# A fused attention and FP4 feed-forward kernel: the order of its last stage, and a down projection whose last piece has full height

## The edit

Four things move inside the last stage, and one piece of work grows:

- At the head of a turn TensorE turns x first and writes it to the gate banks, which need only silu to be done; both halves of the projection follow. Gate's matmuls no longer wait for the product and the first sum; only up's do.
- VectorE's rounding of x moves from ahead of its tile 2 work to the end of tile 1, and GpSimd's last step of x from tile 2 to tile 1.
- The last norm goes from GpSimd (tile 1) to ScalarE (tile 2), and the bias on GpSimd from tile 0 to tile 2.
- The sixth piece of the down projection uses all 128 rows and not 64. The rows that are added hold zeros: the h side is padded with them already, and the weight's rows are filled once.

```diff
+                            if k == len(MOVES) - 1:
+                                dve.memset(env["wdT"][IREST:, IT - 1], 0.0).then_inc(env["w_ready"], 1)
...
                 def turn_xq(m):
                     pe.wait_ge(xq_ready, m + 1)
-                    wait(pe, x3_ready, TT * within(m, -1))
+                    wait(pe, silu_ready, TT * m)
                     wait(pe, xqT_ready, KH * m)
                     for f in range(KH):
                         for t in range(TT):
-                            mm = pe.transpose(psum[:, MIX + f, t * P:(t + 1) * P],
+                            mm = pe.transpose(psum[:, GATE + f, t * P:(t + 1) * P],
...
                 def gate_up(m, t):
                     if t == 0:
                         pe.wait_ge(xqT_ready, KH * (m + 1))
-                        pe.wait_ge(x1_ready, 2 * within(m, 2))
-                    wait(pe, h_ready, TT * m + t)
+                    wait(pe, silu_ready, TT * m + t)
                     for bank, w in ((GATE, wgT), (UP, wuT)):
+                        if bank == UP:
+                            wait(pe, h_ready, TT * m + t)
+                            if t == 0:
+                                pe.wait_ge(x1_ready, 2 * within(m, 2))
...
                 def down(m, t):
                     pe.wait_ge(hT_ready, TT * m + t + 1)
-                    if t < 2:
-                        pe.wait_ge(xqT_ready, KH * within(m, 2))
-                        wait(pe, x3_ready, TT * m)
-                    else:
-                        pe.wait_ge(x3_ready, TT * m + t - 1)
+                    wait(pe, x3_ready, TT * m + t - 1)
                     for k in range(IT):
-                        rows = P if k < IT - 1 else IREST
-                        mm = pe.matmul(psum[:, MIX + t % 2, 0:H], hT[0:rows, t % 2, k * P:(k + 1) * P], wdT[0:rows, k],
+                        mm = pe.matmul(psum[:, MIX + t % 2, 0:H], hT[:, t % 2, k * P:(k + 1) * P], wdT[:, k],
...
                 def body(n, half, q):                      # TensorE
-                    if has(n, 2) and not done(n):
-                        project_out(n + 2, 0)
                     if has(n, 1):
                         turn_xq(n + 1)
                     if has(n, 2) and not done(n):
+                        project_out(n + 2, 0)
                         project_out(n + 2, 1)
...
+                def last_norm(n, half):                    # ScalarE
+                    wait_apart(act, factors_ready, n + 1 + FIRST + 1, fence)
+                    for t in range(TT):
+                        act.activation(x3[:, half, t:t + 1], x3[:, half, t:t + 1], ACT.Identity,
+                                       bias=nmr[:, TT + t:TT + t + 1], scale=rstd[:, TT + t:TT + t + 1]
+                                       ).then_inc(out_ready, 1)
...
                             take_hT(n, t)
+                        if has(n, -1) and t == 2:
+                            last_norm(n - 1, 1 - half)
                         if has(n, 1) and t:
                             size_h(n + 1, t - 1)
...
-                        if has(n, -1) and t == 1:          # GpSimd
-                            last_norm(n - 1, 1 - half)
-                        if has(n, 2) and t == 2:
+                        if has(n, 2) and t == 1:
                             quantised_x(n + 2)
-                        if has(n, 3) and t == 0:
+                        if has(n, 3) and t == 2:
                             add_bias(n + 3, 1 - half, (n + 3) // 2 if isinstance(n, int) else q + 1 + half)
...
-                        if has(n, 2) and t == 2:           # VectorE
-                            grid_x(n + 2)
                         if has(n, 1) and 0 < t < TT - 1:
                             grid_h(n + 1, t - 1)
                         if has(n):
                             second_sum(n, t, half, q)
                             if t:
                                 output_moments(n, t - 1, half)
+                        if has(n, 2) and t == 1:
+                            grid_x(n + 2)
```

More of the change, by code:

```diff
@@ L1564, in take_xqT @@
                         wait(act, gu_ps, TT * m)
-                        act.activation(xqT[:, f], psum[:, MIX + f], ACT.Copy).then_inc(xqT_ready, 1)
+                        act.activation(xqT[:, f], psum[:, GATE + f], ACT.Copy).then_inc(xqT_ready, 1)
                 def take_hT(m, t):
@@ L1619, in _ @@
             def _(pool):
-                fence = sem("pool_fence3")
                 def add_bias(m, half, q):
@@ L1662, in quantised_h @@
                                        ).then_inc(hq_ready, 1)
[L1664 to L1669, removed]
                 def body(n, half, q):
```

## What the kernel has to compute

```python
BLOCK = 16
def fp4_quant_dequant(x):                 # per block of 16 values
    scale = max(max(abs(block)) / 6.0, 1e-12)
    xn = block / scale                    # rounded to the FP4 grid, times scale
    ...
def fp4_linear(x, w):
    return einsum('bsk,nk->bsn', fp4_quant_dequant(x), fp4_quant_dequant(w))

x = _layernorm(x + (attention(x) @ w_out.T + b_out) * 0.1)
gate = fp4_linear(x, w_gate)              # 256 -> 704
y = fp4_linear(x, w_up)                   # 256 -> 704
h = silu(gate) * y
x = _layernorm(x + fp4_linear(h, w_down)) # 704 -> 256
```

## The kernel as it stood

| | before |
|---|---|
| median of 3 runs | 1800.53 us |
| profiled execution, its time / its span | 1803.8 / 1802.0 us |
| TensorE matmul (PE) busy | 1713.2 us, 95% |
| VectorE (DVE) busy | 1490.3 us, 83% |
| ScalarE (ACT) busy | 956.4 us, 53% |
| GpSimd (POOL) busy | 616.1 us, 34% |
| PE busy in 1400 to 1500 us of the span | 98.33 us |
| GpSimd busy in 1400 to 1500 us of the span | 56.39 us |

### One profiled run, no edit

How to read it: one execution, slowest core, us unless ns; L and a number is a source line. 1 busy time by engine, 2 the same in 40 slices (tenths; PEclk the granted TensorE clock), 3 DMA queues, 4 the chain that set the end, 5 groups by cost and what they waited for, 6 DMA issues and landing times. The chain is left out here.

```text
span 1802.0 us, 31217 instructions
## 1 busy us (share of the span) xinstructions
PE 1713.2 (95%) x10436; PEld 944.0 (52%) x10436; DVE 1490.3 (83%) x4738; ACT 956.4 (53%) x1284; POOL 616.1 (34%) x737
## 2 busy tenths in 40 slices
PE   7999999999999999999999999889999999999997
PEld 4555544444434444444444445456666666666665
DVE  7788679888888888888988885588888888888876
ACT  3554466766666766666666666433333433333331
POOL 6866611001020110101101112265555455555543
PEclk9999999999999999999999999899999999999999
DMA  6997645555374655646555542010100000100001
GB/s 192 270 236 209 191 82 77 81 78 101 61 112 68 98 86 74 100 70 101 82 86 87 81 78 58 21 48 3 45 23 23 23 23 23 47 23 23 12 13 35
DMA packets 141807, 141.82 MB, mean 79 GB/s; under 512 B 52710, under 2 KB 106086, under 8 KB 141670
## 3 DMA queue, kind: packets, MB, share of 16 engines
q1 hardware_dynamic: 141676, 140.17, 38.8%
HBM read 87.89 MB, written 42.99 MB: 73 GB/s over the span
## 5 line engine op out<-in xcount | busy, mean ns | idle before, releaser
L370 DVE CUSTOM_DVE_ANT_0 masked<-mx,future 128x512 bf16<-128x512 f32 (+3 forms) x1468 | 733.5, 552 | 113.4 <-PE mx L342 105.1
L1141 ACT ACTIVATE pt<-st 128x1024 f32<-128x1024 f32 (+2 forms) x640 | 578.1, 937 | 272.4 <-PE st L1052 159.9
L1499 PE MATMUL psum<-hold,xqT 128*128 128x352 f32 x1024 | 318.6, 464 | 13.4 <-DVE h L1747 6.4
L342 PE MATMUL mx<-hold 96*128 96x512 bf16 (+3 forms) x1084 | 286.8, 330 | 18.5 <-DVE mneg L370 12.0
L1068 PE MATMUL oo<-pt,vg 128*32 128x512 f32 (+3 forms) x3072 | 300.7, 494 | 0.2 <-ACT pt L1141 0.2
L1049 PE MATMUL st<-hold 99*128 99x512 bf16 (+3 forms) x1152 | 297.9, 328 | 0.1
L1499 PEld LDWEIGHTS psum<-hold,xqT 128*128 128x128 f32 x1024 | 191.0, 192 | 115.5 <-DVE hold L1706 8.4
L342 PEld LDWEIGHTS mx<-hold 96*128 96x128 bf16 x1084 | 94.4, 97 | 219.2 <-DVE mneg L370 146.5
L1052 PE MATMUL st<-identb,future 128*128 128x128 bf16 x1024 | 196.6, 220 | 0.0
L391 POOL CAST mparts<-mneg 128x32 bf16<-128x32 f32 x32 | 6.7, 209 | 552.7 <-DVE mneg L379 540.7
L1522 PE MATMUL psum<-hold,hT 128*128 128x256 f32 (+1 forms) x768 | 188.7, 387 | 0.0
(11 more groups left out here) (132 smaller groups left out, 2153.1 us busy)
## 6 DMA issues: line engine op xcount, KB each, us to landing
hold<-qk_parts SPq DMA_DIRECT2D x288, 128.0 KB, 6.6
qk_parts<-parts SPq DMA_DIRECT2D x128, 192.0 KB, 3.1
attn<-in_x SPq DMA_DIRECT2D x16, 512.0 KB, 5.9
v_gated<-vp SPq DMA_DIRECT2D x16, 512.0 KB, 4.4
vraw<-v_gated SPq DMA_DIRECT2D x32, 256.0 KB, 5.8
attn<-oT SPq DMA_DIRECT2D x256, 32.0 KB
rs<-inverse_sums SPq DMA_DIRECT2D x32, 256.0 KB
hold<-in_x SPq DMA_DIRECT2D x16, 512.0 KB, 4.1
```

The costliest lines, as they stand in the source:

```text
L342: mm = pe.matmul(bank[:, at:at + w], env["qp"][g][0:ROWS, j, qt * P:(qt + 1) * P], env["kp"][g][0:ROWS, j, k0:k0 + w], start=True, stop=True)
L370: dve.tensor_tensor_reduce(out=env["masked"][:, bank_of(e), at:at + w], in0=bank[:, at:at + w], in1=mask, scale=-1.0, scalar=-MASKED, op0= ...
L1141: act.activation(pt[:, s % RING, heads[0]:heads[-1] + 1, 0:w], unit(u), ACT.Exp, scale=EXP_SCALE).then_inc(exp_done, 1)
L1499: mm = pe.matmul(psum[:, bank + part, 0:HALF], xqT[:, k, t * P:(t + 1) * P], w[:, k, part * HALF:(part + 1) * HALF], start=(k == 0), stop= ...
```

## Expected

The prediction took TensorE to bound the last stage, busy 97.48 of 100 us. Full height's 21 us and the heads' 18 us made 39 us less, so 1761 us, with a range of 1749 to 1777.

## On the chip

New time over old: 0.9752, so faster.

The changed kernel took 1756.11 us (median of 4 runs, 1753.49 to 1758.45) against 1799.77 us before on the same chip: 43.7 us less, ratio 0.9752, 95% interval 0.9739 to 0.9764.

What follows compares the result with a forecast made beforehand.

Steps and rivals of the forecast that it cites:

- The change of height costs TensorE, not the short piece: Down projection, last stage: the height change itself holds TensorE up, 0.33 us in each of 64 tiles, 21 us to gain.
- The heads lose their waits: Head of each quad: TensorE's waits for VectorE vanish, about 1.3 us in each of 14 quads, 18 us.
- With the turn first, and only up's matmuls held by the product and the first sum, those waits should vanish: Head of each quad: this order of TensorE's work removes its 1.1 us or more of waits for VectorE.
- Adding the two terms: Whole last stage: 21 us from full height and 18 us from shorter heads sum to 39 us.
- The few waits at the stage's two ends stay about the same: Start and end of the last stage: the few waits there were to stay about the same; no size given.
- VectorE late in every quad: Rounding x at the second tile's end delays the third product: some 3 us per quad added, 1806 us; chance of slower 0.03.
- Norm to ScalarE, bias to the third tile: Last stage: moving the last norm and the bias only balances engines with room; no gain given.

## Looking back

### Why the prediction was right, and where it was not

The forecast was 1761 us, in a range of 1749 to 1777, as 21 us from the full height of the last down piece and 18 us from shorter heads; the head is what TensorE does in a quad of 512 rows ahead of its four tiles. Measured were 1756.11 us, a gain of 43.7 us. The main cause is that TensorE, which bounds this stage, needs 2.73 us less for a quad: 1.36 us because the height of the weights no longer changes twice a tile (4 x 0.34), and 1.37 us because its waits for VectorE at the head of a quad are gone. The new order gives its part alone; the full height needs the new order: with the full height alone the kernel gained 0.53% and a quad 0.67 us, with the new order alone 1.39% and 1.42 us, with both 2.48% and 2.73 us.

**The change of height costs TensorE, not the short piece: right, but its size came out by luck.** The forecast took 0.33 us a tile from one idle gap in the weight loads ahead of the 64-row loads. There are two such gaps in a tile, one at each change of height, 0.66 us together, and TensorE lost only 0.34 us to both. The tile fell from 8.32 to 7.98 us in every kernel with full height. With two adjacent 64-row pieces in the kernel before, the time was 1.0007 of before (0.9989 to 1.0025), with one gap on each side of them as before. The Trainium skill, in TensorEngine Tiling (Array Packing), under Key Properties, says that changing the tiling mode drains TensorE; if loads of 64*128 and 128*128 count as two modes, the gaps at each change of height agree with it.

**The heads lose their waits: right in size, and their gain was 1.37 us a quad for the 1.3 us forecast.** The head fell from 5.80 to 4.45 us. The quad came out at 36.32 us for the 36.5 forecast, VectorE at 92.62 us of 100 for 92%.

**"With the turn first, and only up's matmuls held by the product and the first sum, those waits should vanish": this step failed as a reason.** It gave the whole of the head's gain to TensorE's order and treated the earlier rounding of x only as a risk. With the chain of x (VectorE's rounding and GpSimd's last multiply) put back beside the third tile, and turn and waits left as changed, the kernel took 0.9920 of before and not 0.9752: TensorE then stands idle 1.74 us at each head for the quantised x, since nothing is left ahead of the turn to cover it. And with gate put behind the waits again, turn still in front, it took 0.9863, with a quad of 37.43 us, the same as with all of TensorE's order put back. So two things carry the heads: the chain of x one tile earlier, and gate's matmuls running while VectorE still works on the first sum, that of attention's projection and the input. In the changed kernel that sum ends at 1516.66 us, 1.7 us after gate began at 1514.95:

```profile
1515.38 1.28 DVE L1703 SCALAR_TENSOR_TENSOR hold<-psum,hold 128x512 f32<-128x512 f32 x2
```

The turn in front gains nothing while gate waits, and it makes the early chain necessary. Whether gate could go ahead with the turn in its old place was not tested.

**Adding the two terms: not sound in general.** 21 us for the full height holds only where TensorE's waits are gone. In the old order it gave 9.5 us by the ratio, because the head grew from 5.80 to 6.40 us: VectorE's product was 0.74 us late for a TensorE that had become faster. The product was late because rounding x, 3.5 us long, sat ahead of h's rounding in the third tile, and GpSimd's multiply of h, for which the product waits, came late behind it. With full height, the old order of TensorE and the rounding of x a tile earlier, the projection's wait for the product is gone and the quad is 37.43 us for 38.38; the norm and the bias moved in that kernel too. The sum came out right because both parts were made together.

**"The few waits at the stage's two ends stay about the same": this missed, and it is at least 2.2 us of the 4.7 us between the forecast gain of 39 us and the measured 43.7.** From the first turn of x to the first down the stage became 4.6 us shorter. There the four gate and up groups have no other matmuls between them, and each of the last three waited 1.77, 1.77 and 2.55 us for the product. After, gate waits only for silu, 0.85, 0.85 and 1.29 us, and up's half of the last one 0.91 us more for the product. The longest of these waits before, and then the stretch after:

```profile
1180.07 5.00 PE L1499 MATMUL psum<-hold,xqT 128*128 128x352 f32 x16 [2.55 <-DVE h L1747]
```

```profile
1151.60 6.39 PE L1503 MATMUL psum<-hold,xqT 128*128 128x352 f32 x16 [0.69 <-ACT xqT L1563]
1158.83 5.00 PE L1503 MATMUL psum<-hold,xqT 128*128 128x352 f32 x16 [0.85 <-ACT sg L1576]
1164.68 5.00 PE L1503 MATMUL psum<-hold,xqT 128*128 128x352 f32 x16 [0.85 <-ACT sg L1576]
1170.97 2.63 PE L1503 MATMUL psum<-hold,xqT 128*128 128x352 f32 x8 [1.29 <-ACT sg L1576]
1174.52 2.63 PE L1503 MATMUL psum<-hold,xqT 128*128 128x352 f32 x8 [0.91 <-DVE h L1744]
```

These are 3.90 us of waits for 6.09 before, 2.2 us. With gate put behind the waits again they are 1.77, 1.77 and 3.87 us. Another 1.6 us is the first group, 6.39 us for 7.97; that is not the change's, as the same group took 7.94 us with the new order alone and 6.47 us with TensorE's order put back. It is the granted clock: in the 8 us from this group's start it was 0.62 of full before and 0.82 after, and 0.63 and 0.81 in those two kernels. Before, the group ran at half clock (1.2 GHz) for 6.0 us, to 1162.0 us, and then at full clock (2.4 GHz); after, it ran at half clock for under 3 us, to about 1154.5. In both TensorE had stood idle for 5.0 us ahead of the first turn of x, and why the clock rose sooner in one stays open.

**The risk named: VectorE late in every quad, 3 us each and 1806 us.** It did not come. The third product of a quad does start later after its silu than before, but gate's half of the next group covers it: in the changed kernel it ends at 1503.23 us, 0.7 us after that group began at 1502.51, and TensorE does not stop. The forecast's own terms would have made this case later than it said: without the heads' 18 us, and with 3 us more in each of 14 quads, 1761 us become 1821, not 1806. VectorE is busy 92.62 us of 100, so a further gain of TensorE will meet it.

**Norm to ScalarE, bias to the third tile: open.** The forecast said that they only balance engines with room. They were never put back alone. Both moves stand in all kernels here that were made from the changed one, and in neither of the two made from the kernel before, so their share isn't known. It is part of what is put down to the new order above.

### What to carry to other kernels

A matmul piece of 64 rows among pieces of 128 may be cheaper padded with zeros to full height: here each tile paid 0.34 us for its two changes of height. Let each group of matmuls wait only for the banks that it writes: gate's half running ahead of a late sum was worth 1.11 us a quad here, beside 0.95 us for the earlier rounding of x with the moved norm and bias. Before you add the gains of two parts, ask where the engine that you speed up will next wait for another: a gain on the bounding engine turns into waits wherever a second engine is nearly level.

### What the runs showed of the hardware

- A change of height between 128 and 64 rows shows as 0.33 us of idle time of the weight load at each change, and as 0.34 us of TensorE's time for a tile with two changes, 0.17 us each on average. The matmul rows show no idle time there: the down group shows 0.20 us of it as busy time (2.95 us for 2.75), and the distance from tile to tile shows all of it.
- A 64-row weight load is hardly faster than one of 128 rows: 184 ns against 190 ns. The Trainium skill, in TensorE: Matmul & The Clock Gate, under LDWEIGHTS, says that the load's time depends on the columns and not on the contraction, and these rows agree.
- VectorE and GpSimd slowed each other where their work met. With the chain of x in the third tile the two steps of rounding x took 1.22 and 2.29 us: a GpSimd multiply of h ran from 1524.70 to 1526.99 us, across most of the first step and the start of the second, and itself took 2.29 us and not the 1.39 us of others. In the changed kernel the second step, with no GpSimd work beside it, took 1.22 us in 13 of 13 quads; there the first step took 1.96 us, beside the end of another GpSimd multiply. So moving a VectorE instruction also changes what it collides with: the pair took 3.5 us in the third tile and 3.2 us in the second.
